# Normalisation stages in eight groups of two token tiles instead of four groups of four

**Profile.** How to read it: one execution, slowest core, us unless ns; L and a number is a source line. 1 busy time by engine, 2 the same in 40 slices (tenths; PEclk the granted TensorE clock), 3 DMA queues, 4 the chain that set the end, 5 groups by cost and what they waited for, 6 DMA issues and landing times. The chain is left out here.

```text
span 1713.9 us, 48547 instructions
## 1 busy us (share of the span) xinstructions
PE 1248.7 (73%) x19442; PEld 757.8 (44%) x19442; DVE 1064.0 (62%) x3426; ACT 765.4 (45%) x1346; POOL 407.2 (24%) x629
## 2 busy tenths in 40 slices
PE   4699999655999994099356999967677956166882
PEld 2144445330444453088321444445366842145882
DVE  5588884466888856033476888851754673752664
ACT  3166666351656665044331666673653533241222
POOL 3211110132111101733352111110240010525332
PEclk9599999565999995599775999988886977668996
DMA  3322220313222202130223222105203000023002
GB/s 105 105 77 78 79 76 9 125 59 115 77 82 82 77 12 106 50 82 29 84 69 108 80 85 86 60 19 25 109 1 53 0 3 0 31 104 100 26 26 85
DMA packets 83865, 110.38 MB, mean 64 GB/s; under 512 B 29291, under 2 KB 65691, under 8 KB 82562
## 3 DMA queue, kind: packets, MB, share of 16 engines
q1 hardware_dynamic: 64877, 65.13, 12.5%
q0 software_dynamic: 18256, 41.86, 9.1%
q10 hardware_dynamic: 549, 0.89, 0.2%
HBM read 84.05 MB, written 26.03 MB: 64 GB/s over the span
## 5 line engine op out<-in xcount | busy, mean ns | idle before, releaser
L825 DVE CUSTOM_DVE_ANT_0 biased_scores<-scores_ps,bias_strip 128x512 f32<-128x512 f32 x768 | 498.4, 688 | 130.5 <-PE scores_ps L707 105.8
L798 ACT ACTIVATE probs_t<-scores_t_ps 128x1024 f32<-128x1024 f32 x384 | 392.5, 1023 | 172.6 <-PE scores_t_ps L759 172.1
L707 PE MATMUL scores_ps<-k_split,q_split 48*128 48x512 bf16 x768 | 282.7, 418 | 72.5 <-DMA q_split<-q_scr 57.8
L715 PE MATMUL scores_t_ps<-q_split,k_split 51*128 51x512 bf16 x768 | 251.9, 396 | 0.0
L778 PE MATMUL out_t_ps<-probs_t,v_head 128*32 128x128 f32 x6144 | 242.9, 274 | 0.1
L759 PE MATMUL scores_t_ps<-bias_rows,flip 96*32 96x512 bf16 (+14 forms) x3072 | 220.7, 360 | 0.0
L778 PEld LDWEIGHTS out_t_ps<-probs_t,v_head 128*32 128x32 f32 x6144 | 177.8, 110 | 48.8 <-ACT probs_t L798 0.9
L707 PEld LDWEIGHTS scores_ps<-k_split,q_split 48*128 48x128 bf16 x768 | 67.5, 94 | 241.7 <-DVE neg_max L825 110.3
L1461 POOL DMA_INDIRECT pairs<-slot_result,slot_token x78 | 75.7, 971 | 143.8 <-DVE slot_result L1689 143.8
L1010 POOL DMA_DIRECT2D bias_rows<-bias_parts_scr x48 | 33.1, 691 | 275.5 <-PE scores_t_ps L759 275.5
L247 POOL TENSOR_TENSOR x_res<-x_res,y_sub 128x512 f32<-128x512 f32 x32 | 40.7, 1272 | 225.2 <-ACT y_sub L222 192.8
(11 more groups left out here) (336 smaller groups left out, 2210.0 us busy)
## 6 DMA issues: line engine op xcount, KB each, us to landing
bias_strip<-bias_scr POOLq DMA_DIRECT2D x48, 448.0 KB, 3.9
bias_rows<-bias_parts_scr POOLq DMA_DIRECT2D x48, 186.0 KB, 5.2
slots<-in_slot_fill SPq DMA_DIRECT2D x2, 2535.0 KB, 15.1
slot_rows<-slots SPq DMA_DIRECT2D x6, 780.0 KB, 7.3
q_split<-q_scr SPq DMA_DIRECT2D x93, 48.0 KB
k_split<-k_scr SPq DMA_DIRECT2D x90, 48.0 KB
rows<-pairs SPq DMA_DIRECT2D x16, 256.0 KB, 4.8
q_scr<-parts SPq DMA_DIRECT2D x12, 256.0 KB, 2.1
```

Source lines behind the costliest of these rows:

```text
L707: pe.matmul(s_ps[:, w, :], qs[u][rows, y * P:(y + 1) * P], ks[u][rows, y // TB * S:(y // TB + 1) * S], start=True, stop=True).then_inc(sco ...
L715: pe.matmul(st_ps[:, 2 * (g % 2) + w, :], ks[u][rows, y * P:(y + 1) * P], qs[u][rows, y // TB * S:(y // TB + 1) * S], start=True, stop=Fal ...
L798: ac.activation(probs[:, j % 2, kt, :, :], st_ps[:, 2 * (g % 2):2 * (g % 2) + 2, :], ACT.Exp, scale=-1.0).then_inc(probs_made.sem, 1)
L825: ve.tensor_tensor_reduce(out=biased[:, w, :], in0=s_ps[:, w, :], in1=reversed_row(strip[u], last), scale=1.0, scalar=3e38, op0=ALU.add, o ...
```

**Old kernel.**

- measured, three runs: 1715.06, 1721.90, 1722.93 us; median 1721.9 us
- profiled execution, its own time: 1715.74 us
- its span: 1713.9 us, 48547 instructions
- granted TensorE clock, mean: 0.833
- busy: TensorE, VectorE: 1248.7 us (73%), 1064.0 us (62%)
- busy: ScalarE, GpSimd: 765.4 us (45%), 407.2 us (24%)
- addition in the norm stages (GpSimd L247): 32 of 1272 ns on 128x512
- transposes in the norm stages (L259): 128, median 422 ns

**Computes.**

```python
def _layernorm(x, axis=-1, eps=1e-05):
    m = jnp.mean(x, axis=axis, keepdims=True)
    v = jnp.var(x, axis=axis, keepdims=True)
    return (x - m) / jnp.sqrt(v + eps)

x = x + _layernorm(_L0_attn_ref(_layernorm(x, axis=-1), ...), axis=-1)
x = x + _layernorm(_L0_ffn_ref(_layernorm(x, axis=-1), ...), axis=-1)
...
x = x + _layernorm(_L3_attn_ref(_layernorm(x, axis=-1), ...), axis=-1)
x = x + _layernorm(_L3_ffn_ref(_layernorm(x, axis=-1), ...), axis=-1)
```

**Change tried.** The group size becomes a constant of the norm stage, two tiles (`GT`), so that the stage works on eight groups (`NG`). Every loop, slice and semaphore count of the stage follows. In each group ScalarE now normalises one tile of `x` and VectorE the other. The copies out of PSUM take 256 columns instead of 512. A group's transposes go to one half of one of four PSUM banks in turn; from the fifth group on TensorE waits until ScalarE has copied the group that had the bank before (`turned_act`). The output is stored in eight transfers instead of four.

```diff
--- before.py
+++ after.py
@@ -38,6 +38,9 @@
 HALF = B * S // 2
 BT = REV - W
 EPS = 1e-5
+GT = 2
+NG = T // GT
+BANKS = 4
 
 
 class Signal:
@@ -145,8 +148,9 @@
     stats_ready, dev_ready, scaled, normed = ([net.sig(f"{n}_{r}") for r in ROUND]
                                               for n in ("stats_ready", "dev_ready", "scaled", "normed"))
     normed_rest = net.sig("normed_rest")
-    BY_ACT = TB // 2
+    BY_ACT = GT // 2
     x_added, xt_ready, stored = net.sig("x_added"), net.sig("xt_ready"), net.sig("stored")
+    turned_act = net.sig("turned_act")
     with ExitStack() as ctx:
         if line:
             line.allocate(ctx)
@@ -155,26 +159,28 @@
         sd = net.sb(ctx, f"deviation{k}", [P, 2, T])
         rs = net.sb(ctx, f"inv_deviation{k}", [P, 2, T])
         shift = net.sb(ctx, f"shift{k}", [P, 2, T])
-        xt_ps = net.ps(ctx, f"xt_ps{k}", 4)
+        xt_ps = net.ps(ctx, f"xt_ps{k}", BANKS)
         block = ctx.enter_context(nc.Block())
-        tiles = lambda g: slice(g * TB, (g + 1) * TB)
+        tiles = lambda g: slice(g * GT, (g + 1) * GT)
+        bank = lambda g: xt_ps[:, g % BANKS, 0:GT * P]
 
         def columns(g):
 
             if not chunked:
-                return net.xnT[:, g * S:(g + 1) * S], xt_ps[:, g, :]
-            return (net.xnT[:, :].rearrange("p (n b i) -> p n b i", b=B, i=CH)[:, :, g, :],
-                    xt_ps[:, g, :].rearrange("p (n i) -> p n i", i=CH))
+                return net.xnT[:, g * GT * P:(g + 1) * GT * P], bank(g)
+            part = g % (TB // GT) * GT * P // CH
+            return (net.xnT[:, :].rearrange("p (n b i) -> p n b i", b=B, i=CH)[:, part:part + GT * P // CH, g * GT // TB, :],
+                    bank(g).rearrange("p (n i) -> p n i", i=CH))
 
         @block.vector
         def _(ve):
             def stats(r, g):
 
                 src = (net.y, net.x)[r]
-                for t in range(g * TB, (g + 1) * TB):
+                for t in range(g * GT, (g + 1) * GT):
                     last = ve.bn_stats(st[:, r, t, :], src[:, t, :])
                 net.dve.link(ve, last)
-                for t in range(g * TB, (g + 1) * TB):
+                for t in range(g * GT, (g + 1) * GT):
                     last = ve.bn_aggr(mv[:, r, t, :], st[:, r, t, :])
                 last.then_inc(stats_ready[r].sem, 1)
 
@@ -188,26 +194,26 @@
             def normalize_rest(g):
 
                 ve.wait_ge(scaled[1].sem, scaled[1].at(g + 1))
-                for t in range(g * TB + BY_ACT, (g + 1) * TB):
+                for t in range(g * GT + BY_ACT, (g + 1) * GT):
                     last = ve.tensor_scalar(net.y[:, t, :], net.x[:, t, :], rs[:, 1, t:t + 1], shift[:, 1, t:t + 1],
                                             ALU.mult, ALU.add)
                 last.then_inc(normed_rest.sem, 1)
 
-            for n in range(B + 5):
-                if post and n < B:
+            for n in range(NG + 5):
+                if post and n < NG:
                     stats(0, n)
-                if post and 0 <= n - 1 < B:
+                if post and 0 <= n - 1 < NG:
                     scales(0, n - 1)
-                if pre and 0 <= n - 3 < B:
+                if pre and 0 <= n - 3 < NG:
                     if post:
                         ve.wait_ge(x_added.sem, x_added.at(n - 2))
                     stats(1, n - 3)
-                if pre and 0 <= n - 4 < B:
+                if pre and 0 <= n - 4 < NG:
                     scales(1, n - 4)
                     normalize_rest(n - 4)
             if pre:
-                ve.wait_ge(xt_ready.sem, xt_ready.at(B))
-                ve.tensor_copy(*columns(B - 1))
+                ve.wait_ge(xt_ready.sem, xt_ready.at(NG))
+                ve.tensor_copy(*columns(NG - 1))
 
         @block.scalar
         def _(ac):
@@ -218,23 +224,23 @@
             def normalize(r, g):
                 ac.wait_ge(scaled[r].sem, scaled[r].at(g + 1))
                 src = (net.y, net.x)[r]
-                for t in range(g * TB, g * TB + (TB, BY_ACT)[r]):
+                for t in range(g * GT, g * GT + (GT, BY_ACT)[r]):
                     last = ac.activation(net.y[:, t, :], src[:, t, :], ACT.Identity, bias=shift[:, r, t:t + 1],
                                          scale=rs[:, r, t:t + 1])
                 last.then_inc(normed[r].sem, 1)
 
-            for n in range(B + 6):
-                if post and n < B:
+            for n in range(NG + 6):
+                if post and n < NG:
                     deviation(0, n)
-                if post and 0 <= n - 1 < B:
+                if post and 0 <= n - 1 < NG:
                     normalize(0, n - 1)
-                if pre and 0 <= n - 3 < B:
+                if pre and 0 <= n - 3 < NG:
                     deviation(1, n - 3)
-                if pre and 0 <= n - 4 < B:
+                if pre and 0 <= n - 4 < NG:
                     normalize(1, n - 4)
-                if pre and 0 <= n - 5 < B - 1:
+                if pre and 0 <= n - 5 < NG - 1:
                     ac.wait_ge(xt_ready.sem, xt_ready.at(n - 4))
-                    ac.copy(*columns(n - 5))
+                    ac.copy(*columns(n - 5)).then_inc(turned_act.sem, 1)
             if line:
                 line.scalar(ac)
 
@@ -242,7 +248,7 @@
             @block.gpsimd
             def _(po):
                 if post:
-                    for g in range(B):
+                    for g in range(NG):
                         po.wait_ge(normed[0].sem, normed[0].at(g + 1))
                         po.tensor_tensor(net.x[:, tiles(g), :], net.x[:, tiles(g), :], net.y[:, tiles(g), :], ALU.add)\
                             .then_inc(x_added.sem, 1)
@@ -252,11 +258,13 @@
         if pre:
             @block.tensor
             def _(pe):
-                for g in range(B):
+                for g in range(NG):
                     pe.wait_ge(normed[1].sem, normed[1].at(g + 1))
                     pe.wait_ge(normed_rest.sem, normed_rest.at(g + 1))
-                    for t in range(TB):
-                        last = pe.transpose(xt_ps[:, g, t * P:(t + 1) * P], net.y[:, g * TB + t, :], net.ident[:, :])
+                    if g >= BANKS:
+                        pe.wait_ge(turned_act.sem, turned_act.at(g - BANKS + 1))
+                    for t in range(GT):
+                        last = pe.transpose(bank(g)[:, t * P:(t + 1) * P], net.y[:, g * GT + t, :], net.ident[:, :])
                     last.then_inc(xt_ready.sem, 1)
                 if line:
                     line.tensor(pe)
@@ -269,18 +277,19 @@
                 line.store(sp)
             if not pre:
                 out = net.d["out"].rearrange("(t p) c -> p t c", p=P)
-                for g in range(B):
+                for g in range(NG):
                     sp.wait_ge(x_added.sem, x_added.at(g + 1))
                     sp.dma_start(out[:, tiles(g), :], net.x[:, tiles(g), :]).then_inc(stored.sem, 16)
-                sp.wait_ge(stored.sem, stored.at(16 * B))
+                sp.wait_ge(stored.sem, stored.at(16 * NG))
 
     for r, on in enumerate((post, pre)):
         if on:
             for s in (stats_ready[r], dev_ready[r], scaled[r], normed[r]):
-                s.close(B)
-    x_added.close(B if post else 0)
-    xt_ready.close(B if pre else 0)
-    normed_rest.close(B if pre else 0)
+                s.close(NG)
+    x_added.close(NG if post else 0)
+    xt_ready.close(NG if pre else 0)
+    normed_rest.close(NG if pre else 0)
+    turned_act.close(NG - 1 if pre else 0)
 
 
 class QkvWeights:
```

**Estimate beforehand.** VectorE was taken to pace the middle stages: 3.0 us more work less 1.3 us gained is 1.7 us for each of seven, about 12 us, plus 1 us for the first; 1721.9 + 13 = 1735 us, between 1724 and 1746 us.

**Effect.** The edit cost 1.9% of the run time.

| | before | after |
|---|---|---|
| median of the runs | 1720.6 us | 1751.17 us |
| ratio of after to before | | 1.0188, 95% interval 1.0167 to 1.0209 |
| span of the profiled execution | 1713.9 us | 1748.6 us |
| granted TensorE clock, mean | 0.833 | 0.826 |

The changed kernel is slower by 1.9%, about 31 us. That it would be slower was forecast. How much was not: 1751 us lies above the forecast range.

A forecast was written before the change was run, and what follows sets the result against it.

The forecast's parts named there:

- VectorE paces the stage: In a middle normalisation stage the other engines follow VectorE; one second-round group takes it 2.09 us without a gap.
- The wait for a PSUM bank: In the normalisation stages TensorE's bank wait should cost nothing, since four groups lie between.
- The fixed work: In a middle stage, parts not halved with the groups give VectorE some 3.0 us more.
- reciprocal and shift: Same cost on 2 columns as on 4; 1.5 us more in a middle stage's second round, 1.0 us in the first.
- The statistics: Each of eight more statistics steps in a middle stage repeats a drain of about 0.06 us, 0.5 us together.
- filling and draining: Middle stage gains roughly 0.5 + 0.3 us in draining and 0.5 us net from earlier filling; 1.3 us subtracted.
- The first stage: The first normalisation stage grows by 1 us.
- the last: Last normalisation stage adds nothing: shorter filling and doubled square roots cancel.
- the sum: Each of seven middle stages grows by 3.0 - 1.3 = 1.7 us, about 12 us together.
- an engine that might start sooner: GpSimd, with ScalarE and TensorE, might start earlier in each stage, shortening filling and draining beyond the count.
- What the prediction feared most: Filling and draining shorten by 1 us more per stage than counted, giving 1727 us, no change; chance of same 0.24.

**Why the prediction had the direction right and the size wrong.**

**The main cause.** Eight groups of two tiles instead of four groups of four made the kernel 1.0188 times as long (interval 1.0167 to 1.0209), some 31 us, because VectorE, which paces a middle normalisation stage, got longer there in two ways. It repeats fixed work for every group. And it is held up by GpSimd's addition of the residual in every turn of the loop in which the two rounds of the stage overlap, which they now do for several turns. An ordinary middle stage (five of the seven, all but the two ahead of attention) went from 17.44 to 22.20 us, 4.76 us more. With the addition cut to 4 of 128 channels it took 19.53 us, so the additions hold the stage up by 2.67 us. In the kernel before they did so by 0.48 us, read from the trace (three shifts of 0.30, 0.33 and 0.33 us instead of 0.16). So 2.2 us of the growth are GpSimd's, and 2.6 us are the fixed work less what the finer groups give back. Over the first eight stages the small addition took off 18.4 us in the profiled executions, of 35.3 us by which they had grown; what the additions cost the kernel before in all eight was not measured by a run.

**That VectorE paces the stage was right.** In the changed kernel it works through a turn of 2.72 us with no pause over 0.04 us. Its busy time in the stage grew from 14.9 to 19.7 us, which is the whole growth, and its idle time stayed at 2.5 us. The wait for a PSUM bank cost nothing, as forecast: the bank that the fifth group uses had been copied at 309.53 us, 7.7 us before that group's transposes.

**The fixed work was right in kind and too small in size.** The prediction put reciprocal and shift at the same price for two columns as for four, 2.5 us more for a stage; the reciprocal takes 0.13 us on two columns and 0.14 us on four, the shift 0.16 us on either, and the 0.25 and 0.37 us that they occupy with their waits, four additional times each, are those 2.5 us. The Trainium skill, "VectorE: DVE Perf Modes", section on the TRN2 errata, says that VectorE's instructions that read SBUF pay a fixed extra latency each, whatever their size; the trace agrees, with 0.14 us for four columns against 0.13 us for two. The statistics were put at 0.5 us more (0.06 us for each additional group) and cost 1.2 us: two tiles take 0.67 us where four took 1.19 us, 0.15 us more for each pair of groups, eight times. Of these 3.7 us, filling and draining give back some 1.1 us, 1.3 us were forecast. Net of that the forecast was 1.7 us a stage, and 2.6 us came. The first stage, which has no addition, grew by 1.2 us where 1 us was forecast; the last, for which nothing was forecast, got 1.0 us shorter. With the same fixed work alone put into the kernel with four groups (statistics, reciprocal and shift in two halves) the kernel took 1.0142 of before (1.0113 to 1.0171) and the stage 3.08 us more. Of these, 0.88 us are a new collision with GpSimd, while the 0.48 us of held-up shifts fell away; 2.7 us are left, which fits the 2.6 us.

**The step that failed: the sum had VectorE's instructions at the lengths that they had in the four-group schedule, and no term for GpSimd.** The prediction saw GpSimd only as an engine that might start sooner. But VectorE's normalisation of one tile takes 0.35 us alone and 0.84 us beside the addition of 0.72 us, in five of eight groups of every ordinary middle stage. 5 x 0.49 us, and one shift of 0.37 instead of 0.16 us, make 2.66 us a stage. Less the 0.48 us that the stage already had before, the missing term is 2.2 us, more than the net 1.7 us that the sum came to. A smaller miss is the term for the statistics, 0.5 us forecast and 1.2 us measured. That the long instructions wait for GpSimd, and are neither due to ScalarE's pace nor a gap that would have been there anyway, is shown by three runs. With the small addition the same normalisation took 0.34 us in the same place. With the normalisation alone moved elsewhere in the turn it was short again, but in three turns the shift then stood beside the addition and took 0.71 instead of 0.16 us, and the stage took 20.90 us. With both moved out of the addition's way in the overlap, and the same instructions, the stage took 20.07 us and the kernel 1.0137 of before (1.0111 to 1.0164). Some 0.5 us of that last gain come from the new order itself, as the normalisation no longer waits for its own shift.

**Why the kernel before paid little of it.** The second round's normalisation runs four turns behind the first round. With four groups the last addition has only just begun when the first normalisation of `x` runs: 309.44 us against 309.03 us, and it was the addition that grew, from 1.26 to 1.32 us. With eight groups the same lag of four turns leaves five of the eight additions in turns in which the second round normalises. That could have been read ahead of the result. The loop's lag stands in the code, and the trace of before has the price in the very stage that was read for the prediction: a shift of 0.33 instead of 0.16 us at 306.94, which ends with the addition. In the stage ahead of attention 2 two tiles took 1.24 instead of 0.60 us beside other GpSimd work.

**A rule that fits.** The Trainium skill, "SBUF — State Buffer", section "Who interferes with whom", says that VectorE and GpSimd share a pair of SBUF ports; a VectorE instruction in a two-port mode, as `tensor_scalar` can be, or one with two inputs in SBUF beside a GpSimd instruction that reads SBUF, and GpSimd's instruction exclude each other for their whole length, while a VectorE instruction with one SBUF input outside those modes is not affected. The runs agree in all three parts: the normalisation of one input took 0.84 for 0.35 us, the shift with two inputs 0.71 for 0.16 us, and the statistics, with one input, kept their 0.47 to 0.48 us for two tiles when the addition ran beside them. No run shows the mode that the normalisation was in. The section also says that whoever issues first keeps the ports. At the starts in the profile that does not show here: the normalisation starts at 308.75 and the addition at 308.78 us, yet the normalisation waited. Whether starts that are 0.03 us apart in the profile tell who issued first, no run here shows.

**What the range missed.** With all else as forecast, the 1735 us and the missing 2.2 us for each of seven stages make 1750 us, above the upper end of 1746 us; the statistics add some 5 us and the last stage takes off 1. 1751 us were measured. What the prediction feared most, that finer groups shorten filling and draining by 1 us more than it counted, did not come: the last wait did fall from 1.81 to 0.92 us, but together they gave back 1.1 us and not 2.3.

**What stays open.** The stage ahead of attention 1 grew by 6.0 us, more than the others. VectorE waits there for GpSimd's first addition, 2.8 us before and 4.8 us after. With small groups VectorE comes to that wait sooner, since less of the first round can be done by that turn of the loop, and the addition starts 7.2 us into the stage before and 7.6 us after. That start moves by itself: in the changed kernel with the group size set back to four tiles, so with the schedule of before, it came at 8.2 us and the stage took 1.0 us longer than before, 22.87 us. So 1 us of the 6.0 may not be the change's at all. No run was made on what keeps GpSimd so long there.

**What to carry to other kernels.**

Before groups in a pipeline are made finer, count for the engine that paces it what each group costs it regardless of size, and draw up which instructions of the other engines will stand beside its own in a steady turn; the lag between rounds, in groups, decides that. Where VectorE paces, a GpSimd addition beside its `tensor_scalar` or its two-input instructions is a term of the sum however little VectorE has to do: beside an addition of 0.72 us it was 0.49 us here for a normalisation and 0.55 us for a shift of two columns. Put work that the addition did not slow here, such as the statistics, where GpSimd runs; and check what then moves beside the addition.

**What the hardware showed that was not expected.**

- An instruction on two columns can be held up as long as one on 128: the shift took 0.71 us instead of 0.16 us beside an addition of 0.72 us, the normalisation 0.84 instead of 0.35.
- Moving the instruction that was held up let another step into its place. The gain was 1.30 us a stage and not 2.9, and came to 2.13 us only when both were out of the way in the overlap.
- A GpSimd addition of 8 columns, 0.20 us long, that began 0.02 to 0.04 us behind the normalisation added nothing to it (0.34 to 0.35 us).
